# Second attention in 32-bit floats without low halves, first x tiles loaded in joint thirds, new orders of work

### Which function is being tuned?

```python
h = einsum("bnf,ef->bne", patches(x), W) + b               # 46 patches of 90*16 per clip, 192 features
n = layernorm(h)                                           # first attention: one head, causal
h = h + softmax(causal(n@Wq @ (n@Wk).T)) @ (n@Wv)
n = layernorm(h)                                           # second attention: 12 heads of 16, 46 x 46 a clip
logits = n @ W_gate.T + b_gate                             # 8 experts, top 2, rank 16
qkv = n @ W_qkv.T + b_qkv + 2 * sum_of_top2(weight * (n @ A.T) @ B_lora.T)
att = softmax(q @ k.T * 16**-0.5)                          # per clip and head
h = h + (att @ v) @ W_proj.T + b_proj
```

### Which lines change?

The second attention's q, k, v2 and transposed probabilities are kept in one 32-bit tile each, and their products are single 32-bit matmuls. The VectorE steps `ql`, `kl`, `cvl` and `p2l` are gone; `qh`, `kh`, `cvh`, `p2h` of ScalarE become `qc`, `kc`, `cvc`, `p2c`, which write 32 bits. With `POOL_PAIRS = 0` VectorE normalizes all eight pairs straight from PSUM (`on`), where six went by a ScalarE copy (`onc`), a VectorE reciprocal and a GpSimd product (`onp`). The thirds of x of tiles 0 and 1 are laid side by side in memory and loaded by one transfer (two transfers with rows of 512 elements become one with rows of 1,024). The lists of all engines and `RING` are in new orders. All loads stay on one queue.

```diff
-POOL_PAIRS = 6
+POOL_PAIRS = 0
...
-        qs = sb("qs", [P, NUNIT, 2, HT], F16)
-        ks = sb("ks", [P, NUNIT, 2, 2, HT], F16)
+        qs = sb("qs", [P, NUNIT, HT])
+        ks = sb("ks", [P, NUNIT, 2, HT])
...
-        p2T = sb("p2T", [P, 2, 2, PAIRS_OF_HEADS, P], F16)
+        p2T = sb("p2T", [P, 2, PAIRS_OF_HEADS, P])
...
+        def load_xp(eng, q):
+            if q == 0:
+                eng.wait_ge(s_onerow, 1)
+            eng.dma_start(raw[0:KR, x_part(q)], x[:, x_part(q)]).then_inc(s_xp[q], 16)
...
-            load_xp(0, 0)
-            load_xp(1, 0)
-            load_w(1)
+            load_xp(sp, 0)
+            load_w(sp, 1)
...
-            def p2l(p):
-                dve.wait_ge(s_p2h, p + 1)
-                nc.vector.tensor_tensor(p2T_used(p, 1), ps_p_used(p), p2T_used(p, 0), ALU.subtract).then_inc(s_p2l, 1)
-
...
                 for c in range(CHUNKS):
-                    for n, (q_part, k_part) in enumerate(SPLIT):
-                        for b, wide in enumerate((SLOT, NT)):
-                            for g in range(2):
-                                rows = slice(SLOT * half + 2 * HD * g, SLOT * half + 2 * HD * (g + 1))
-                                t0 = PT * c + NT * b
-                                last = mm(two_banks("s", p)[SLOT * b:SLOT * b + wide, g, PT * c:PT * (c + 1)],
-                                          qs[rows, u, q_part, t0:t0 + wide], ks[rows, u, k_part, :, t0:t0 + NT], start=n == 0, stop=n == 2)
+                    for b, wide in enumerate((SLOT, NT)):
+                        for g in range(2):
+                            rows = slice(SLOT * half + 2 * HD * g, SLOT * half + 2 * HD * (g + 1))
+                            t0 = PT * c + NT * b
+                            last = mm(two_banks("s", p)[SLOT * b:SLOT * b + wide, g, PT * c:PT * (c + 1)],
+                                      qs[rows, u, t0:t0 + wide], ks[rows, u, :, t0:t0 + NT], start=True, stop=True)
...
                 for j in range(PAIRS_OF_HEADS):
-                    for n, (p_part, v_part) in enumerate(SPLIT):
-                        for b, wide in enumerate((SLOT, NT)):
-                            last = mm(pv_heads(p)[SLOT * b:SLOT * b + wide, 2 * j:2 * j + 2, :], p2T[:, p % 2, p_part, j, SLOT * b:SLOT * b + wide],
-                                      v2[:, v_part, :, 2 * p + b, j, :], start=n == 0, stop=n == 2)
+                    for b, wide in enumerate((SLOT, NT)):
+                        last = mm(pv_heads(p)[SLOT * b:SLOT * b + wide, 2 * j:2 * j + 2, :], p2T[:, p % 2, j, SLOT * b:SLOT * b + wide],
+                                  v2[:, :, 2 * p + b, j, :], start=True, stop=True)
                 last.then_inc(p_pv, 1)
```

More of the change, by code:

```diff
@@ L183, in audio_tower @@
         adT = sb("adT", [NR, 2, TOK], F16)
[L185 to L188 removed]
+        qs = sb("qs", [P, NUNIT, HT])
+        ks = sb("ks", [P, NUNIT, 2, HT])
+        v2_room = sb("v2", [P, CLIPS * HEADS * (HD + 1)])
+        v2 = v2_room[:].rearrange("p (o c j e) -> p o c j e", o=2, c=CLIPS, j=PAIRS_OF_HEADS)
         mx = sb("mx", [P, NPAIR, HEADS])
@@ L201, in audio_tower @@
         s_w = [sem(f"tok_w_loaded_{i}") for i in range(PARTS)]
-        s_xp = [sem(f"x_tile{t}_loaded_{i}") for t in range(PARTED) for i in range(PARTS)]
+        s_xp = [sem(f"x_first_tiles_loaded_{i}") for i in range(PARTS)]
         s_x = [sem(f"x_tile{t}_loaded") for t in range(PARTED, NTILE)]
@@ L281, in audio_tower @@
         p_q = sem("q_done")
-        s_qh = sem("q_high")
-        s_ql = sem("q_low")
+        s_q = sem("q_copied")
         p_k = sem("k_done")
-        s_kh = sem("k_high")
-        s_kl = sem("k_low")
+        s_k = sem("k_copied")
         p_cv = sem("v2_done")
-        s_cvh = sem("v2_high")
-        s_cvl = sem("v2_low")
+        s_v2 = sem("v2_copied")
         s_h2b = sem("h2b_ready")
@@ L296, in audio_tower @@
         p_p = sem("p2_transposed")
-        s_p2h = sem("p2T_high")
-        s_p2l = sem("p2T_low")
+        s_p2T = sem("p2T_copied")
         p_pv = sem("attn2_done")
@@ L336, in bank_free, with x_part @@
                         break
-        def x_part(t, q):
-            t0, n = TILES[t]
-            return slice(KC * t0 + KP * n * q, KC * t0 + KP * n * (q + 1))
+        def x_part(q):
+            return slice(PARTED * KP * P * q, PARTED * KP * P * (q + 1))
         def x_chunk(t, j):
             t0, n = TILES[t]
+            if t < PARTED:
+                at = P * (KP * (PARTED * (j // KP) + t) + j % KP)
+                return slice(at, at + P)
             return slice(KC * t0 + n * j, KC * t0 + n * (j + 1))
@@ L367, in audio_tower, with p2T_used @@
         LATE_LOW = {"ga": 2, "qk": 4, "lora": 6, "v2": 8, "pr": 10}
-        def p2T_used(p, part):
-            return p2T[:, p % 2, part].rearrange("p (a b) (c q) -> p a (b c) q", a=2, q=SLOT)[..., 0:NT]
+        def p2T_used(p):
+            return p2T[:, p % 2].rearrange("p (a b) (c q) -> p a (b c) q", a=2, q=SLOT)[..., 0:NT]
         def ps_p_used(p):
@@ L385, in v2_bank, with v2_place @@
             return bank("cv", u)[v2_rows(odd), 0:BCLIPS * D // 2].rearrange("p (h e) -> p h e", e=HD)
-        def v2_place(u, odd, part):
-            return v2[v2_rows(odd), part, odd, BCLIPS * u:BCLIPS * (u + 1), :, 0:HD].rearrange("p c j e -> p (c j) e")
+        def v2_place(u, odd):
+            return v2[v2_rows(odd), odd, BCLIPS * u:BCLIPS * (u + 1), :, 0:HD].rearrange("p c j e -> p (c j) e")
         def ot_used(p):
@@ L394, in o2T_cols, with load_w, load_bt, load_wqk @@
             return o2T[:, parts, PT * p:PT * (p + 1)].rearrange("p a (b q) -> p a b q", b=2)
+        def load_w(eng, q):
+            eng.dma_start(w_raw[0:KR, KP * q:KP * (q + 1), :], w_tok_in[:, KP * q:KP * (q + 1), :]).then_inc(s_w[q], 16)
+        def load_xp(eng, q):
+            if q == 0:
+                eng.wait_ge(s_onerow, 1)
+            eng.dma_start(raw[0:KR, x_part(q)], x[:, x_part(q)]).then_inc(s_xp[q], 16)
+        def load_bt(eng):
+            eng.dma_start(w_raw[KR:KR + 1, 0, :], b_tok_in).then_inc(s_bt, 16)
+        def load_wqk(eng):
+            eng.dma_start(wqk[:], wqk_in).then_inc(s_wqk, 16)
+        def load_wv(eng):
+            eng.dma_start(wv[:], wv_in).then_inc(s_wv, 16)
+        def load_late(eng):
+            eng.dma_start(late[:], late_in).then_inc(s_late, 16)
+        def load_bq(eng):
+            eng.dma_start(b_qk[:], b_qk_in).then_inc(s_bql, 16)
+        def load_x(eng, t):
+            t0, n = TILES[t]
+            eng.wait_ge(s_onerow, 3)
+            eng.dma_start(raw[0:KR, KC * t0:KC * (t0 + n)], x[:, KC * t0:KC * (t0 + n)]).then_inc(s_x[t - PARTED], 16)
         block = ctx.enter_context(nc.Block())
@@ L399, in _ @@
         def _(sp):
[L400 to L426, removed]
             def store(t):
@@ L431, in store @@
                 sp.dma_start(out[t0:t0 + n, :], h2b[0:n, t, :]).then_inc(s_out, 16)
-            load_bt()
-            load_w(0)
-            load_xp(0, 0)
-            load_xp(1, 0)
-            load_w(1)
[L438 to L450, removed]
+            load_bt(sp)
+            load_w(sp, 0)
+            load_xp(sp, 0)
+            load_w(sp, 1)
+            load_xp(sp, 1)
+            load_w(sp, 2)
+            load_xp(sp, 2)
+            load_wqk(sp)
+            load_wv(sp)
+            load_bq(sp)
+            load_x(sp, 2)
+            load_x(sp, 3)
+            load_late(sp)
+            load_x(sp, 4)
+            load_x(sp, 5)
             store(0)
@@ L569, in _ @@
             rstd1(2)
+            rstd1(3)
+            rstd1(4)
             rstd2(0)
-            rstd1(3)
             rstd2(1)
-            rstd1(4)
+            h2b_(0)
+            h2b_(1)
+            rstd1(5)
+            h2b_(2)
             rstd2(2)
-            rstd1(5)
+            h2b_(3)
             rstd2(3)
             rstd2(4)
[L578 to L581, removed]
             h2b_(4)
@@ L670, in adh, with qc, kc @@
                 copy(adT[:, 0, a:b], bank("at", u)[:, 0:b - a], 1 / WS).then_inc(s_adh, 1)
-            def qh(u):
+            def qc(u):
                 act.wait_ge(p_q, u + 1)
-                copy(qs[:, u, 0, :], bank("q", u)[:, 0:HT]).then_inc(s_qh, 1)
-            def kh(u):
+                copy(qs[:, u, :], bank("q", u)[:, 0:HT]).then_inc(s_q, 1)
+            def kc(u):
                 act.wait_ge(p_k, u + 1)
@@ L680, in kh, with cvc @@
                 for odd in range(2):
-                    nc.scalar.activation(ks[:, u, 0, odd, :], bank("k", u)[:, 0:HT], ACT.Identity, scale=k_mask[:, odd:odd + 1]).then_inc(s_kh, 1)
-            def cvh(u):
+                    nc.scalar.activation(ks[:, u, odd, :], bank("k", u)[:, 0:HT], ACT.Identity, scale=k_mask[:, odd:odd + 1]).then_inc(s_k, 1)
+            def cvc(u):
                 act.wait_ge(p_cv, u + 1)
@@ L687, in cvh @@
                 for odd in range(2):
-                    copy(v2_place(u, odd, 0), v2_bank(u, odd), VS / WS).then_inc(s_cvh, 1)
```

(421 more changed lines are left out.)

18 lines of the change are left out of this document (6 added, 12 removed), and 26 rows, old and new, of the table RING.

### What did one profiled run look like?

The page is one execution under the profiler, slowest core; times in us unless marked ns, Lnnn a source line. Parts: engine busy times, 40 slices in busy tenths (PEclk is TensorE's granted clock), DMA queues, the critical chain, the costliest instruction groups (busy, mean ns, idle before and its releaser), DMA issues.

```text
span 106.4 us, 4090 instructions; the slowest of 8 cores (103.6 to 106.4 us)
## 1 busy us (share of the span) xinstructions
PE 94.1 (88%) x1727; PEld 84.3 (79%) x1727; DVE 71.3 (67%) x201; ACT 46.3 (44%) x121; POOL 27.6 (26%) x82
## 2 busy tenths in 40 slices
PE   3965979589999999999999999999969889599990
PEld 3954967389999999999888778898858679499880
DVE  4920005950379974674776999999898599588981
ACT  4000002500479234543457735777395258357430
POOL 6999305000020345000153490060101001001300
PEclk9999999967999999999999999999999999957999
DMA  0899999998993000000000000000000001000104
GB/s 1 247 221 256 268 209 215 231 217 334 223 217 101 6 0 3 0 0 0 0 6 9 0 6 0 6 0 6 6 0 6 6 0 46 0 6 6 37 25 120
DMA packets 3019, 8.09 MB, mean 76 GB/s; under 512 B 346, under 2 KB 1217, under 8 KB 2873
## 3 DMA queue, kind: packets, MB, share of 16 engines
q1 hardware_dynamic: 3001, 7.83, 29.0%
HBM read 7.27 MB, written 0.57 MB: 74 GB/s over the span
## 4 chain that ended last, share of the span: by engine, by line
PE 68%; DMA 14%; DVE 7%; SPq 5%; issue 4%
PE ps L1220 17%; DMA raw<-x 14%; PE ps L1190 11%; PE ps L1445 5%; PE ps L1430 5%; PE ps L1397 4%; PE ps L1356 4%; PE ps L1366 4%; PE ps L1418 3%; PE ps L1244 2%; SPq L406 2%; PE ps L1306 2%; PE ps L1402 2%; PE ps L1307 2%; PE ps L1246 1%
## 5 line engine op out<-in xcount | busy, mean ns | idle before, releaser
L1220 PE MATMUL ps<-w_raw,raw 120*128 120x192 f32 (+3 forms) x144 | 27.5, 344 | 3.3 <-DMA raw<-x 3.3
L1220 PEld LDWEIGHTS ps<-w_raw,raw 120*128 120x128 f32 (+3 forms) x144 | 24.7, 196 | 4.5 <-issue 2.4
L552 POOL TENSOR_TENSOR o<-pvs,rc 110x192 f32<-110x192 f32 x6 | 3.0, 513 | 24.9 <-DVE rc L1025 24.9
L595 ACT ACTIVATE h<-ps 128x192 f32<-128x192 f32 (+1 forms) x6 | 1.9, 324 | 15.8 <-DVE st L887 15.8
L887 DVE BATCH_NORM_STATS2 st<-ps 128x6 f32<-128x192 f32 (+1 forms) x6 | 2.2, 363 | 9.7 <-PE ps L1220 9.7
L595 ACT ACTIVATE v<-ps 46x384 f16<-46x384 f32 (+2 forms) x14 | 5.9, 418 | 3.0 <-PE ps L1402 2.8
L532 POOL TENSOR_TENSOR ve<-mv,eps 128x1 f32<-128x1 f32 (+1 forms) x12 | 2.4, 196 | 18.5 <-DVE mv L889 18.5
L1356 PE MATMUL ps<-x2T,w_qk 128*64 128x92 f16 x240 | 6.5, 204 | 0.5 <-issue 0.5
L534 POOL TENSOR_TENSOR rs<-ve,minus_half 128x1 f32<-128x1 f32 (+1 forms) x12 | 6.6, 551 | 0.9
L595 ACT ACTIVATE p2T<-ps 128x552 f16<-128x552 f32 x8 | 4.9, 630 | 4.4 <-PE ps L1445 3.0
L1397 PE MATMUL ps<-w_v,x2T 128*46 128x96 f16 x160 | 5.8, 207 | 1.0 <-issue 1.0
(11 more groups left out here) (151 smaller groups left out, 225.2 us busy)
## 6 DMA issues: line engine op xcount, KB each, us to landing
raw<-x SPq DMA_DIRECT2D x3, 720.0 KB, 18.0
raw<-x SPq DMA_DIRECT2D x6, 240.0 KB, 7.7
late<-late_in SPq DMA_DIRECT2D x1, 1293.0 KB, 21.5
w_raw<-w_tok_in SPq DMA_DIRECT2D x3, 360.0 KB, 7.2
raw<-x SPq DMA_DIRECT2D x1, 540.0 KB, 25.0
out<-h2b SPq DMA_DIRECT2D x5, 96.0 KB, 1.7
wqk<-wqk_in SPq DMA_DIRECT2D x1, 384.0 KB, 12.0
wv<-wv_in SPq DMA_DIRECT2D x1, 192.0 KB, 12.4
```

What stands on the lines that cost most here:

```text
L595: return nc.scalar.activation(out_, in_, ACT.Copy, scale=scale)
L1220: last = mm(bank("tok", t)[0:n, 0:D], raw[rows, x_chunk(t, j)], w_raw[rows, j, :], start=j == 0, stop=j == KC - 1)
```

### What were the times without the change?

| | before |
|---|---|
| median of 3 runs | 108.53 us (107.74 to 127.94) |
| profiled execution, its own time | 108.2 us |
| its span, slowest core | 106.4 us (cores 103.6 to 106.4) |
| PE matmuls busy | 94.1 us (88%), 1727 instructions |
| PE weight loads busy | 84.3 us (79%) |
| VectorE, ScalarE, GpSimd busy | 71.3, 46.3, 27.6 us |
| VectorE, low halves of v2, k, q (8, 8, 4 times) | 4.4, 3.6, 1.8 us |
| chain that ended last | PE 68%, DMA 14%, DVE 7% |
| DMA | 8.09 MB, nearly all before 34 us |

### What was expected?

Took TensorE as the bound from 21.6 us on, apart from a few late holes. Savings 0.8 + 1.7 + 0.6 + 0.3 = 3.4 us off 108.5, less about 0.4 of new waits: 105.5 us, between 102.5 and 109.5.

### What happened to the run time?

Run time went down by 4.6%.

The changed kernel takes 103.20 us (102.69 to 103.55, 4 runs), against 109.13 us (107.74 to 127.94, 4 runs) for the kernel before beside it: a ratio of 0.954, 95% interval 0.944 to 0.964, so 4.6% faster. Ratios here leave out executions in which one die was disturbed, so they can differ a little from the ratio of the medians, and the cores shown further on for the last three experiments are ones at full granted clock. All eight cores are faster: 99.3 to 101.0 us in the profiled execution, where before they took 103.6 to 106.4.

What follows compares the result with a forecast made beforehand.

Steps and rivals of the forecast that it cites:

- Scores cost no change, values 0.1 us less a pair.: Second attention on TensorE: scores about 0.47 us a pair, values 0.5 to 0.6; 0.8 us less over eight pairs.
- The rival of the prediction: Second attention's scores: 32-bit matmuls overlap by twos or not, 0.95 to 1.9 us a pair; slower by over 2%: chance 0.17.
- The late holes of 1.02 and 1.29 us are waits for small VectorE work.: TensorE's late idle times: waits for small work such as VectorE's low halves; most, about 1.7 us, would close.
- One low half less in the last pair's chain, 0.6 us.: Kernel's end: one low half of 0.7 us leaves the last pair's serial chain, counted as 0.6 us saved.
- Joint thirds 0.3 us.: Load of x: same bytes in longer rows on the same queue shrink the 14.49 us load chain by 0.3 us.
- The new orders count as nothing.: Engine lists in new orders: counted as no gain.
- New waits behind the extra VectorE work, 0.4 us.: VectorE, taking over GpSimd's normalizing products: about 0.4 us of new waits, subtracted from the gain.

Runs made afterwards that it cites:

- the last three experiments: Changed kernel with 16-bit products, constant low halves: 0.976; kernel before with 32-bit products, all low halves made: 0.980; kernel before with two of three 16-bit products: 0.970.

### Why was the prediction right in direction and range, and wrong in most of its terms?

The forecast was 105.5 us, between 102.5 and 109.5; measured were 103.2 us, 4.6% or about 5 us under the kernel before. The largest cause found is that the second attention's products became 32-bit matmuls, which are 192 matmuls and 192 weight loads fewer and run at a slower pace each. In this part of the old kernel TensorE was held up by the supply of its own instructions, and with fewer of them at a slower pace it no longer is. With this alone put into the old kernel, and every low half still computed by VectorE and waited for, the ratio was 0.980 (0.974 to 0.987); with the low halves gone as well it was 0.981 (0.970 to 0.991). TensorE's idle time between 56 and 94 us, the median of the cores, fell from 3.45 us to 1.05 and 0.6 us in these two. A forecast on a false reading of the holes landed in its range partly by luck: its errors lie on both sides.

- **"Scores cost no change, values 0.1 us less a pair."** Wrong, with the wrong sign for values. A pair's scores went from 0.48 to 0.62 us and its values from 0.66 to 0.81, and over eight pairs the two cost 1.6 us more, where 0.8 us less was forecast. The overlap of array tiles is there in 32 bits: 24 instructions of 78 ns each (an estimate, scaled from 163 ns for 192 columns) would be 1.9 us alone, and took 0.62. It isn't fourfold (0.47 us) but threefold. The 24 instructions of the values took 34 ns each, more than the 29 ns that their columns alone were estimated at and with nothing gained from two column tiles; why stays open. The rival of the prediction, overlap by twos or none with 110 us, didn't happen.
- **"The late holes of 1.02 and 1.29 us are waits for small VectorE work."** Wrong, and it is the step that matters most. The hole of 1.02 us lies between the eighth and ninth of ten matmuls of one projection, where nothing is waited for. The hole of 1.29 us lies where a step starts, but nothing releases it either, and it comes exactly 375 matmuls, three times 125, after the first. With the new orders, 16-bit products and no low halves at all, the kernel had 3.0 us of such holes on core 5 (median of the cores 1.6) and a ratio of 0.976, slower than the changed kernel's 0.954. With 32-bit products and all low halves, those inside steps were gone on every core. So the forecast of 1.7 us back from holes had the right sign for a reason that doesn't hold, and was too small: TensorE's idle time between 56 and 94 us fell by 3.3 us, which paid for the dearer matmuls too.
- **What the holes are.** In the kernel before, every such hole, on all eight cores, begins at the same instructions: after 950, 1075, 1200, 1325 and 1450 matmuls (on one core also after 1575 and 1699), steps of 250 instructions with the weight loads. Waits for other engines' data would fall where the lists of steps put them, not at equal distances. From 57 to 85 us on core 5 the only DMA traffic is blocks of about 16.5 KB, 256 instructions of 64 bytes. They were moved at 71.1, 74.9, 78.8 and 82.6 us, one in 3.8 us, and TensorE resumed 2.3 to 2.9 us after the start of a block each time. That is about 15 ns per TensorE instruction. A pair's 16-bit scores are 72 instructions, weight loads included, in 0.48 us, 7 ns each; in 32 bits 48 in 0.62 us, 13 ns each, and its values 48 in 0.81 us, 17 ns each. The Trainium skill, Runtime: NRT & Kernel Launch, section Instruction fetch mechanics, says that instructions are refilled in blocks of 16 KiB, 256 instructions; the trace agrees (33 GB/s over 0.5 us). It also calls the cost of crossing a block mostly hidden; here it was not, with 2.0 to 4.0 us of holes on a core after 50 us, and the measurement decides. What in the supply takes 2.3 to 2.9 us stays open.
- **Number or pace.** A slower pace by itself closes holes but saves no time; what can save time is that fewer instructions have to come. With two of the three 16-bit products left, which are as few instructions as the 32-bit form at the old pace, the ratio was 0.970 (0.963 to 0.976), and the holes fell from 2.9 to 1.8 us (median of the cores); in 32 bits they fell to nothing. So both count for the holes. How the 2% divides between them no run separates, as that run's products also took TensorE some 2 us less.
- **"One low half less in the last pair's chain, 0.6 us."** Not shown separately, and too large: all low halves together were worth about 0.2 us on the middle core (2.45 us gained without them, 2.25 with them) and nothing that the times resolve.
- **"Joint thirds 0.3 us."** Undersized: alone they gave a ratio of 0.988, 1.3 us. The load chain ran longer than I weighed it on the late cores; over the eight cores the last token product started at 50.5 to 54.1 us before (median 51.5) and at 50.0 to 51.1 us with the joint thirds (median 50.6). The longer rows and the fewer transfers weren't told apart.
- **"The new orders count as nothing."** The times agree within their intervals (0.959 without them, 0.954 with). The traces show 1.2 us on the middle core, 101.1 to 99.9 us, 1.0 us of it behind the last pair's scores.
- **"New waits behind the extra VectorE work, 0.4 us."** There are none: in the changed kernel TensorE is idle for 0.13 us between 56 and 94 us. The 32-bit products alone (0.981) times the joint thirds (0.988) make 0.969, and everything but the orders gave 0.959 (0.945 to 0.973): VectorE normalizing all pairs in GpSimd's place cost nothing that can be seen, and isn't shown to have gained.

### What carries over to other kernels?

Before a hole on TensorE is put down to a semaphore, look at where in its step it falls: one in the middle of a row of matmuls that waits for nothing can be a matter of instruction supply, above all where many short matmuls follow each other. Then count the instructions up to each hole, on several cores: equal distances tell it. Taking VectorE's low halves away didn't close such holes here. Fewer and heavier instructions were faster although their sum of work was larger. And on eight cores, look at the spread of a load's end over the cores, not at one core's chain: the change of transfers that moved the middle core's load-bound stage by 1 us moved the slowest by 3.

### What was not expected of the hardware?

- TensorE can be held up by its own instructions: one block of 256 in 3.8 us, resuming 2.3 to 2.9 us after the block began to move, in a stretch where its 16-bit matmuls and weight loads took 7 to 9 ns each. The holes stood 250 of its matmuls and weight loads apart, at the same counts on all cores.
- Small 32-bit matmuls in different array tiles do overlap: 12 products of 92 columns, 24 instructions, in 0.62 us, where 78 ns each (scaled from 163 ns for 192 columns) would make 1.9 us.
- 32-bit products of 34 columns are bound by something other than columns: 24 instructions in 0.81 us are 34 ns each, while 34 columns, scaled from the 163 ns of 192 columns, would be 29 ns even without overlap.
